# Weight transfers issued by SyncE, weight work last on ScalarE, and FFN buffers placed over early-dying attention buffers

### Which function is being tuned?

```python
def attn(x):                       # x: [16, 2048, 1024], 16 heads of 64
    q, k, v = proj(Wq), proj(Wk), proj(Wv)
    k = k / norm(k); rho = (1 - lam(mean(k))) * gamma(mean(k))   # per token and head
    S = rho * S + (1 - rho) * outer(v, k); y = q @ S             # a scan over tokens
    return y @ Wo.T
def bitlinear(x, w, b):            # activations rounded to int8 steps per token,
    return aq(x) @ wq(w).T + b     # weights to -1, 0, 1 by the mean of |w| over the whole matrix
def ffn(x):
    h = bitlinear(layernorm(x, ln1_w, ln1_b), w1, b1)            # 1024 -> 4096
    return bitlinear(layernorm(gelu(h), ln2_w, ln2_b), w2, b2)   # 4096 -> 1024
x = x + layernorm_(attn(layernorm_(x)))
x = x + layernorm_(ffn(layernorm_(x)))
```

### What does the change do?

GpSimd no longer issues the transfers of FFN weight tiles; SyncE does, at the head of the next slot. ScalarE sums or rounds its tiles at the end of its slot. On-chip buffers are allocated in another order, so that those of the FFN half overlie others of the attention half; W1, half of W2 and three rows of `xq` are requested in slot 30, the broadcast rows in GpSimd's turn 31, and VectorE and GpSimd do the first FFN norm ahead of the last output norm. Some steps within a slot change places.

```diff
     p1 = ExitStack()
-    TB = pt(p1, "TB", [128, 1024], BF16)
-    KO = pt(p1, "KO", [128, 1024])
     QB = [pt(p1, "QBa", [128, 512]), pt(p1, "QBb", [128, 512])]
     AY = pt(p1, "AY", [128, 1024])
+    KO = pt(p1, "KO", [128, 1024])
+    TB = pt(p1, "TB", [128, 1024], BF16)
     DS = pt(p1, "DS", [128, 512])
...
     wk_sb, wq_sb, wv_sb, wo_sb = wsb
+
+    xnT = [sb1("xnT%d" % i, [128, 8 * PT], BF16) for i in range(3)]
+    wst = [sb1("wst%d" % i, [128, 1024], F32) for i in range(5)]
+    xin = [sb1("xin0", [128, D], F32), sb1("xin1", [128, D], F32)]
+    ksq = sb1("ksq", [128, D], F32)
+    wmk = sb1("wmk", [128, 1024], BF16)
+    wqo = [sb1("wqo%d" % i, [128, 1024], F8) for i in range(4)]
...
@@ sync_program (load_fw, next_tile and put_tile come from gpsimd_program, unchanged)
         for c in range(NTT + 1):
+
+            for n in sum_at.get(c - 1, []):
+                next_tile(n)
+            for n in quant_at.get(c - 1, []):
+                put_tile(n)
             if 1 <= c and c + 8 < NTT:
                 load_x(c + 8)
...
+            if c == 0:
+                for k in range(5):
+                    load_fw(k)
...
-            if c == NTT - 1:
+            if c == NTT - 2:
 
                 q.wait_ge(k_full, NTT)
                 q.wait_ge(qv_full, 8 * NP)
+                q.wait_ge(kred_done, NTT)
                 for i in range(4):
                     q.wait_ge(wqo_st[i], 16 * 16)
+                q.wait_ge(xn_ready, NTT)
+                load_xq(0)
                 for j in range(4):
                     q.dma_start(
                         w1r[:].rearrange("p (k n) -> p k n", k=8)[:, :, j * 1024:(j + 1) * 1024],
                         qw1_s.rearrange("(k p) n -> p k n", p=128)[:, :, j * 1024:(j + 1) * 1024]
                     ).then_inc(w1_in[j], 16)
...
-        q.wait_ge(x2_ready, NTT)
-        for i in range(2):
-            q.wait_ge(x2_st[i], 16 * (NTT // 2))
...
+                load_xq(1)
+                load_w2(0)
+                load_w2(1)
+                load_xq(2)
+
+        q.wait_ge(o_full, NTT)
+        load_w2(2)
+        load_w2(3)
         q.dma_start(b2x[:], b2_d.broadcast_to([128, D])).then_inc(bias_in, 16)
-        for j in range(4):
-            load_w2(j)
-        for c in range(2, 4):
-            load_xq(c)
+        load_xq(3)
@@ gpsimd_program
         for c in range(NTT + 1):
-            if c == 1:
-                q.wait_ge(wcast_v, 12)
-                q.wait_ge(wcast_s, 20)
-                for k in range(5):
-                    load_fw(k)
+            if c == NTT - 1:
+
+                q.wait_ge(k_full, NTT)
+                q.wait_ge(qv_full, 8 * NP)
+                q.wait_ge(fw_q, 64)
+                for (dst, row, width) in ((ln1w, 0, D), (ln1b, 1, D), (ln2w, 2, HID), (ln2b, 3, HID)):
+                    q.dma_start(dst[:], ln_d[row:row + 1, 0:width].broadcast_to([128, width])
+                                ).then_inc(rows_in, 16)
+                q.dma_start(b1x[:], b1_d.broadcast_to([128, HID])).then_inc(rows_in, 16)
+            if c == NTT:
+                q.wait_ge(v1_ready, 1)
+                q.tensor_tensor(sm1[:, 1:2], sm1[:, 0:1], mhalf[:], ALU.pow).then_inc(r1_ready, 1)
             if c >= 1:
                 q.wait_ge(v_out, c)
                 L.done(q.tensor_tensor(smo[:, 1:2], smo[:, 0:1], mhalf[:], ALU.pow), r_out)
-
-            for n in sum_at.get(c - 1, []):
-                next_tile(n)
-            for n in quant_at.get(c - 1, []):
-                put_tile(n)
+            if c % 2 and c + 1 < NTT:
+                mask(c + 1)
+            if c + 7 < NTT:
+                pow_in(c + 7)
             if c % 2 and c + 2 < NTT:
                 mask(c + 2)
-            if c + 7 < NTT:
-                pow_in(c + 7)
-            if c % 2 == 0 and c + 2 < NTT:
-                mask(c + 2)
@@ tensor_program
             if p + 1 < NP:
                 qv_proj(p + 1, 4 * i)
                 qn += 1
-            scores(c, 1)
-            if p + 1 < NP:
                 qv_proj(p + 1, 4 * i + 1)
                 qn += 1
+            scores(c, 1)
...
-        e.wait_ge(x2_ready, NTT)
@@ vector_program
+            if c == NTT:
+
+                e.wait_ge(rows_in, 5 * 16)
+                e.wait_ge(xn_ready, NTT)
+                for i in range(4):
+                    e.wait_ge(wqo_st[i], 16 * 16)
+                L.settle()
+                step(e.tensor_copy(identh[:], identb[:]))
+                norm_in_a(0)
+                norm_in_b(0)
+            nextgate = i == 1 and c + 4 < NTT
+            if gating:
+                gate_om(p + 1)
             if c >= 1:
                 ln_out_a(c - 1)
             if c < NTT:
                 decay_scores(c, 0)
-            if gating:
-                gate_om(p + 1)
             if c >= 1:
                 ln_out_b(c - 1)
             if c < NTT:
+                weigh_v(c)
                 decay_scores(c, 1)
             if gating:
                 gate_bias(p + 1)
             if c < NTT:
-                weigh_v(c)
                 scale_q(c)
                 shrink_state(c)
...
-            for n in quant_at.get(c, [])[:2]:
+            for n in quant_at.get(c, [])[:1]:
                 quant_tile(n)
@@ scalar_program
-            if c < NTT and i == 0 and not last:
-                gate_end(p + 1)
-            if c + 1 < NTT:
+            if c < NTT and i == 0:
+                decay(c + 1, 0)
+                if not last:
+                    gate_end(p + 1)
+            if c < NTT and not last:
+                unload_qv(p + 1, 4 * i)
+            if i == 1 and c + 1 < NTT:
                 decay(c + 1, 0)
             if c < NTT and not last:
-                unload_qv(p + 1, 4 * i)
                 unload_qv(p + 1, 4 * i + 1)
...
-            if c == 14:
-                e.wait_ge(th_ready, 1)
-            weights(0, 2)
             if c < NTT:
                 unload_y(c)
...
             if c + 7 < NTT:
                 ln_in_c(c + 7)
-            weights(2, 3)
             if i == 1 and c + 4 < NTT:
                 gate_log(p + 2)
-            weights(3, 9)
+            if c == 14:
+                e.wait_ge(th_ready, 1)
+            weights(0, 1)
             if i == 1 and c + 4 < NTT:
                 gate_rho(p + 2)
-
-        e.wait_ge(x2_ready, NTT)
-        for i in range(2):
-            e.wait_ge(x2_st[i], 16 * (NTT // 2))
+            weights(1, 9)
+
+        L.settle()
+        e.wait_ge(xn_ready, NTT)
```

More of the change, by code:

```diff
@@ L102, in build_program @@
     wk_sb, wq_sb, wv_sb, wo_sb = wsb
+    xnT = [sb1("xnT%d" % i, [128, 8 * PT], BF16) for i in range(3)]
[4 more added lines that the diff above has]
+    wqo = [sb1("wqo%d" % i, [128, 1024], F8) for i in range(4)]
+    Ktok = [sb1("Ktok%d" % i, [128, PAIR * D], BF16) for i in range(3)]
+    Eb = [sb1("E%d" % i, [128, H * CH], F32) for i in range(3)]
+    QV = [sb1("QV%d" % i, [128, 8 * 2 * PT], BF16) for i in range(2)]
     tri = sb1("tri", [128, 128], F32)
@@ L106, in build_program @@
     glb = sb1("glb", [128, 4 * H], F32)
-    xin = [sb1("xin0", [128, D], F32), sb1("xin1", [128, D], F32)]
     xres = [sb1("xres0", [128, D], F32), sb1("xres1", [128, D], F32)]
     xn = [sb1("xn0", [128, D], BF16), sb1("xn1", [128, D], BF16)]
[L110 to L113, removed]
     Pb = [sb1("Pb%d" % i, [128, 8 * CH], F32) for i in range(2)]
@@ L121, in build_program @@
     Sbf = sb1("Sbf", [128, D], BF16)
[L122 to L125, removed]
     absacc = sb1("absacc", [128, 64], F32)
@@ L159, in build_program @@
     w2r = sb2("w2r", [128, 32 * D], F8)
-    identh = sb2("identh", [128, 128], F16)
+    b1x = sb2("b1x", [128, HID], BF16)
     ln1w = sb2("ln1w", [128, D], F16)
@@ L164, in build_program @@
     ln2b = sb2("ln2b", [128, HID], F16)
-    b1x = sb2("b1x", [128, HID], BF16)
+    h1 = [sb2("h1a", [128, D], F16), sb2("h1b", [128, D], F16)]
+    qxfm = [sb2("qxfm0", [128, D], BF16), sb2("qxfm1", [128, D], BF16)]
+    identh = sb2("identh", [128, 128], F16)
     dsc = [sb2("dsc0", [128, 128], BF16), sb2("dsc1", [128, 128], BF16)]
[L167 to L174, removed]
     bns = sb2("bns", [128, 12], F32)
     mv1 = sb2("mv1", [128, 2], F32)
+    sm1 = sb2("sm1", [128, 8], F32)
+    c1col = sb2("c1col", [128, 2], F32)
     mv3 = sb2("mv3", [128, 2], F32)
-    sm1 = sb2("sm1", [128, 8], F32)
     sm2 = sb2("sm2", [128, 8], F32)
     sm3 = sb2("sm3", [128, 4], F32)
-    c1col = sb2("c1col", [128, 2], F32)
     c2col = sb2("c2col", [128, 2], F32)
@@ L184, in build_program @@
     gsq = sb2("gsq", [128, 2 * 4], F32)
+    xq = sb2("xq", [128, 6 * D], F32)
+    b2x = sb2("b2x", [128, D], F32)
+    gel = [sb2("gel0", [128, HID], F16), sb2("gel1", [128, HID], F16)]
+    qhfm = sb2("qhfm", [128, HID], BF16)
+    fout = sb2("fout", [128, D], F32)
+    junk = sb2("junk", [128, 1024], F16)
     p2.close()
@@ L373, in spread_p, with load_fw, next_tile, put_tile @@
                             rows.broadcast_to([64, 8 * CH])).then_inc(p_in[c % 2], 16)
```

(174 more changed lines are left out.)

### What did one profiled run look like?

How to read it: one execution, slowest core, us unless ns; L and a number is a source line. 1 busy time by engine, 2 the same in 40 slices (tenths; PEclk the granted TensorE clock), 3 DMA queues, 4 the chain that set the end, 5 groups by cost and what they waited for, 6 DMA issues and landing times.

```text
span 2037.2 us, 33491 instructions; the slowest of 8 cores (2007.3 to 2037.2 us)
## 1 busy us (share of the span) xinstructions
PE 1676.6 (82%) x11058; PEld 920.1 (45%) x11058; DVE 1415.6 (69%) x2250; ACT 1030.6 (51%) x1812; POOL 259.0 (13%) x393
## 2 busy tenths in 40 slices
PE   0558878777777777763399999999999999999997
PEld 0245545455444445441145444444444444544443
DVE  3257656666788877772277777877777778777774
ACT  2266767666666666660144445445454454444542
POOL 0002222122222222230000000000000000000000
PEclk9788989898888888986699999999999999999998
DMA  7356767767666667666601101101011010110100
GB/s 235 106 188 215 245 226 229 226 222 226 212 206 208 204 209 208 208 218 157 163 5 39 42 22 42 38 25 42 22 42 42 22 42 22 42 42 22 42 21 22
DMA packets 70201, 241.90 MB, mean 119 GB/s; under 512 B 8720, under 2 KB 18064, under 8 KB 65552
## 3 DMA queue, kind: packets, MB, share of 16 engines
q1 hardware_dynamic: 47808, 160.58, 24.6%
q0 software_dynamic: 22224, 79.18, 12.3%
HBM read 200.93 MB, written 42.47 MB: 119 GB/s over the span
## 4 chain that ended last, share of the span: by engine, by line
PE 59%; DVE 12%; DMA 12%; ACT 7%; issue 7%; POOL 1%; DVEq 0%; SPq 0%; ACTq 0%; POOLq 0%
PE F L755 21%; PE F1a L738 11%; PE F1b L738 11%; PE KO L564 4%; DMA s_wst<-w2T 3%; PE QBb L579 3%; DVE s_wmk L944 2%; DMA s_E<-lts 2%; DMA s_wst<-w1T 2%; DVE s_wqo L948 2%; PE TPa L721 2%; DMA s_b1x<-b 2%; DMA pts<-s_ltp 2%; PE TPb L721 2%; PE F1a L742 1%
## 5 line engine op out<-in xcount | busy, mean ns | idle before, releaser
L755 PE MATMUL F<-s_w2r,s_qhfm 128*128 128x512 fp8e4 x2048 | 464.2, 380 | 0.5 <-ACT s_qhfm L1341 0.5
L755 PEld LDWEIGHTS F<-s_w2r,s_qhfm 128*128 128x128 bf16 x2048 | 195.5, 98 | 213.9 <-issue 3.0
L738 PE MATMUL F1a<-s_w1r,s_qxfm 128*128 128x512 fp8e4 x1024 | 245.9, 384 | 5.0 <-ACT s_qxfm L1341 5.0
L738 PE MATMUL F1b<-s_w1r,s_qxfm 128*128 128x512 fp8e4 x1024 | 241.9, 379 | 0.0
L664 PE MATMUL KO<-s_wo,s_Yfm 128*128 128x512 bf16 x512 | 135.0, 424 | 56.9 <-ACT s_Yfm L1259 42.8
L1351 ACT ACTIVATE s_gel<-F1a,s_c1col 128x1024 f16<-128x1024 f32 x64 | 71.1, 1111 | 197.3 <-PE F1a L742 197.3
L1238 ACT ACTIVATE s_E<-s_E,s_ebias 128x128 f32<-128x128 f32 x512 | 156.0, 388 | 21.7 <-POOL s_E L475 21.6
L738 PEld LDWEIGHTS F1a<-s_w1r,s_qxfm 128*128 128x128 bf16 x1024 | 101.0, 99 | 128.7 <-issue 10.7
L738 PEld LDWEIGHTS F1b<-s_w1r,s_qxfm 128*128 128x128 bf16 x1024 | 98.9, 98 | 113.5
L564 PE MATMUL KO<-s_wk,s_xnT 128*128 128x512 bf16 x512 | 134.5, 422 | 15.9 <-DVE s_ksm L844 13.3
L1050 DVE TENSOR_REDUCE s_sm<-s_gel 128x1 f32<-128x4096 f16 x32 | 141.4, 4420 | 3.5
(11 more groups left out here) (175 smaller groups left out, 2897.2 us busy)
## 6 DMA issues: line engine op xcount, KB each, us to landing
s_E<-lts SPq DMA_DIRECT2D x32, 1024.0 KB, 8.3
s_wst<-w1T POOLq DMA_DIRECT2D x64, 512.0 KB, 7.6
s_wst<-w2T POOLq DMA_DIRECT2D x64, 512.0 KB, 8.0
s_xin<-x SPq DMA_DIRECT2D x32, 512.0 KB, 5.4
s_Pb<-pts SPq DMA_DIRECT2D x64, 256.0 KB, 8.3
s_xres<-x SPq DMA_DIRECT2D x32, 512.0 KB, 6.0
x2s<-s_xres SPq DMA_DIRECT2D x32, 512.0 KB, 8.7
s_xq<-x2s SPq DMA_DIRECT2D x32, 512.0 KB, 4.1
```

Of the source, the lines that this page charges most:

```text
L738: i = e.matmul(F1[n % 2][:, half * 512:(half + 1) * 512], qxfm[c % 2][:, kc * 128:(kc + 1) * 128], w1r[:, lo:lo + 512], start=(kc == 0), s ...
L755: i = e.matmul(F2[:, eh * 512:(eh + 1) * 512], qhfm[:, kc * 128:(kc + 1) * 128], w2r[:, kc * D + eh * 512:kc * D + (eh + 1) * 512], start= ...
```

### What were the times without the change?

| what | value |
| --- | --- |
| median time | 2036.8 us |
| profiled execution: its own time | 2038.81 us |
| profiled execution: span of the slowest core | 2037.2 us |
| TensorE busy, share of span | 1676.6 us, 82% |
| VectorE busy | 1415.6 us, 69% |
| ScalarE busy | 1030.6 us, 51% |
| 500 to 800 us: TensorE, VectorE, ScalarE busy | 225.88, 240.49, 189.38 us of 300 |
| 300 to 500 us: the same | 154.61, 129.07, 133.34 us of 200 |
| 950 to 980 us: the same | 0, 0, 0 us of 30 |
| 1200 to 1980 us: TensorE busy | 780.00 us of 780 |

### What happened to the run time?

Faster: a run takes 2.6% less time than it did.

The changed kernel takes 1981.65 us (median), 0.974 of the time before (95% interval 0.9724 to 0.9755): 54.7 us faster between the medians, where 71.8 us were forecast.

The account below looks back on a forecast made before the run. The prediction saw two stretches that matter: 55 us without a matmul at the turn, and attention chains held by weight-tile and E loads. 2036.8 - 38 (turn) - 26 (summing) - 8 (rounding) = 1964.8, so 1965 us, range 1925 to 2004.

Parts of the forecast that it names:

- The turn: From attention to FFN: earlier requests for W1, W2, xq and rows save 38 of 55 us without a matmul.
- the rows about 25 us earlier: At the turn: the broadcast rows are requested about one slot, some 25 us, earlier, on buffers that die sooner.
- 10 us for the norm and transpose: At the turn: about 10 us of norm and transpose stay out of the 55 us without a matmul.
- The summing slots: Attention, 13 slots: weight work last and SyncE issuing give tile loads most of a slot to land; 26 us saved.
- about 2 us a slot: Attention: the saving expected from each of 13 summing slots, 26 us together.
- The rounding slots: Attention, 16 slots: VectorE is busier and chains are made of computing, so only 0.5 us each, 8 us saved.
- TensorE's wait for the masked scores: Rounding slots: 89.0 us over 26 waits, partly filled by the projection put before the scores' second half.
- The way to the other side: SyncE's in-order waits queue E, P and gate transfers: 3 us in each of 30 slots, 2089 us; slower: chance 0.05.

### Why was the prediction right about the time and wrong about its parts?

**The cause of the measured outcome.** The kernel became 54.7 us faster as the sum of two gains and one loss: 49.0 us less in the slots that sum the FFN weights and 21.5 us less at the turn from attention to FFN, against 24.7 us more in the slots that round the weights (median core). The main cause is that the transfers of FFN weight tiles no longer pass through GpSimd: with GpSimd issuing them again, and nothing else undone, the changed kernel took 2032.0 us, 0.9986 of the time before. Before the change, tile loads held 83.6 us of the chain of waits in the summing slots, and after it none. But the issuer alone is not the whole of it. What made GpSimd costly was in good part its lateness: with the requests still on GpSimd but ahead of its wait for the output norm, the kernel took 2007.9 us, so 24.1 of the 50.3 us came back. The rest of the change, with GpSimd issuing, gives 26.7 us in the summing slots and 21.7 us at the turn, and only comes to nothing because it loses 52.0 us in the rounding slots. The gain at the turn does not depend on who issues the tiles (83.1 us against 83.3). Along one path of kernels, each a step nearer to the change, the median core's span went like this:

- SyncE issuing, alone on the kernel before: 17.8 us less (2021.8 to 2004.0), nearly all in the summing slots.
- Then all reorderings but ScalarE's weight work, and the earlier loads: 64.7 us less (to 1939.3), of which 15.3 in the summing slots, 22.1 in the rounding slots and 26.4 at the turn.
- Then ScalarE's weight work last: 36.1 us more (to 1975.4), 14.5 us less in the summing slots and 49.5 us more in the rounding slots.

SyncE's share depends on what stands beside it: 17.8 us in the kernel before, 49.5 us in the changed one (2024.9 - 1975.4). That this is so because weight work last leaves less of a slot for a late tile is argued and not tested. Whether the reorderings on TensorE, VectorE and GpSimd would gain anything with GpSimd issuing and the weight work in its old place was not run.

**The turn, forecast 38 us less, measured 21.5.** The mechanism was right for the first FFN chunk: the 35.88 us of the row b1x left the chain, and by the median core the first FFN projection starts 45.1 us after the residual add of chunk 29 instead of 83.3, 38.2 us earlier. (The prediction had the rows about 25 us earlier; they were requested 40 us earlier, 0.6 us after that add instead of 41.0.) What failed is that only this first chunk was counted. The second came 38.8 us behind the first instead of 22.1. W1's four requests now stand in SyncE's program ahead of the load of the last residual row: two of them held SyncE for 19.26 and 11.39 us, and the row was requested only behind them. The wait for b2x ahead of the whole FFN half held VectorE 12.2 us more. With that row requested first and that wait moved to its first use the turn took 67.1 us instead of 83.3. I had allowed 10 us for the norm and transpose and a few for transfers that run into each other, but looked at no engine that issues them.

**The summing slots, forecast 26 us less, measured 49.0.** The sign was right: tile loads of 13 us left the chain. The prediction put the gain on ScalarE's weight work standing last together with SyncE issuing, and both count: the first was worth 14.5 us with SyncE issuing, and SyncE issuing alone 19.2 us. The reorderings within the slots gave 15.3 us more and had no term of their own. The size failed too: "about 2 us a slot" was a guess far below the 13 us that the chain showed as a wait; 3.8 us a slot were measured. Not all of the 83.6 us of tile loads turned into gain, as the loads of `E` took some of their place.

**The rounding slots, forecast 8 us less, measured 24.7 us more.** This step failed outright. The prediction said that chains made of computing would change little there, and that TensorE's wait for the masked scores would be filled in part. TensorE's wait stayed (85.3 us against 89.0 from 200 to 900 us). What it missed is that in these slots two engines share each tile: ScalarE rounds it and VectorE quantises it in the same slot. Moving the first to the end of its slot makes the second wait (67.7 us in 23 waits, 6.5 us in 5 before), and VectorE is the busiest engine there. With the rounding alone put back the slots took 398.3 us instead of 446.3, and the kernel 1930.2 us, 51 us less than the change. (TensorE's mean granted clock in these slots rose with it, from 0.84 to 0.89, and is in these numbers.) In the summing slots each tile belongs to one engine, and the same move gained 14.5 us.

**The way to the other side.** The prediction named SyncE's in-order waits as the strongest danger, at 3 us in each of 30 slots. Something of that kind is there, at a smaller price. In the kernel before with SyncE issuing alone, the loads of `E` (the decays, which come back from DRAM) held 80.7 us of the chain in the summing slots instead of 26.1, and that kernel was still 17.8 us faster. In the changed kernel they hold 39.8 us, and at the turn SyncE's order and the wait for b2x together cost 16 us. Whether `E` lands later because of what SyncE requests ahead of it was not tested.

That the total came out inside the range was in part luck. Two terms were too hopeful, by 16.5 us at the turn and 32.7 us in the rounding slots, and one too cautious, by 23.0 us in the summing slots. This leaves a net 26 us too much of the 72 forecast, by the median core. Without the cautious term the error would have been 49 us, more than the 39 us that the range allowed on that side.

### What carries over to other kernels?

Before work is moved to the end of an engine's slot, ask for each piece whether another engine consumes it in the same slot: sums that nobody waits for can go last, a first half of a shared job cannot (48 us here). A transfer request is as late as whatever its issuing engine waits for ahead of it, so read the time from "buffer free" to "requested" in the trace (0.4 us with SyncE, 6.5 to 8.9 us with GpSimd) before blaming the transfer. And when requests are moved earlier, look for what the issuing queue does next, and follow the second chunk as well as the first: a small load behind 4 MB of requests, and a wait placed ahead of its first use, had cost 16 us.

### What was not expected of the hardware?

Requests are not free for the engine that issues them. Loading W1 in four requests of 1 MB took SyncE 0.4 to 3.1 us each on the profiled core of the kernel before and 1.9 to 19.3 us each in the changed one, where the broadcast rows from GpSimd's queue were under way; on the eight cores the longest of the four took 3.0 to 5.1 us before and 15.0 to 20.0 us after. That the rows are the cause wasn't tested. The Trainium skill, "DMA: Bandwidth & Descriptors", section "Issuing engines are not separate DMA queues", says that issuing from several engines saves only the time a sequencer takes to initiate a transfer, "which is usually small relative to the DMA itself". For one tile transfer the traces agree: 0.54 us a request on GpSimd, beside a median landing of 8 to 10 us. Many of them can still stand on the chain: with GpSimd issuing in the changed kernel, ahead of its wait for the output norm, they held 18.3 us of it in the summing slots. For W1 at the turn the measurement differs: 19.26 us of issuing in a group of four that landed 13.6 to 37.3 us after their requests.

By the median core, VectorE was busy longer with the same 494 instructions of the rounding slots where GpSimd issued late, behind its wait for the output norm: 331.9 us against 311.6 with SyncE issuing. With GpSimd issuing early, ahead of that wait, it was 312.1 us, so it is not GpSimd's issuing as such that costs VectorE. The traces show what it is. In the kernel with late requests the mask of `E` stands behind them and, in every second chunk, runs while VectorE multiplies Q by the gates in `Pb`; from the timeline of that kernel (620 to 690 us; start us, us):

```profile
668.09 3.29 DVE L923 TENSOR_TENSOR s_Qp<-s_QV,s_Pb 128x1024 bf16<-128x1024 bf16 x1
668.27 2.02 POOL L494 TENSOR_SCALAR_AFFINE_SELECT s_E<-s_E 128x2048 f32<-128x2048 f32 x1
```

The same multiply from 460 to 930 us, first there and then in the changed kernel (ns, shortest/median/longest):

```profile
L923 DVE TENSOR_TENSOR s_Qp<-s_QV,s_Pb x15: 1225/3262/5261, 458.8 to 905.3; 128x1024 bf16<-128x1024 bf16 x15
```

```profile
L922 DVE TENSOR_TENSOR s_Qp<-s_QV,s_Pb x16: 1215/1216/1226, 466.2 to 905.4; 128x1024 bf16<-128x1024 bf16 x16
```

On all eight cores of that kernel the 64 multiplies that overlap a mask took 3.25 to 5.28 us and the 56 that do not 1.22 to 1.23 us. In the rounding slots of the kernels compared here, every VectorE instruction that ran over 0.3 us longer than the shortest of its kind overlapped a mask; the added time is 30.0 us a core with late requests, 9.0 with early ones and 9.1 with SyncE issuing. How much of that reached the length of the slots was not taken apart.
